# Attention kernel: the order and the place in memory of the direct key transfers

**Profile.** The page is one execution under the profiler, slowest core; times in us unless marked ns, Lnnn a source line. Parts: engine busy times, 40 slices in busy tenths (PEclk is TensorE's granted clock), DMA queues, the critical chain, the costliest instruction groups (busy, mean ns, idle before and its releaser), DMA issues.

```text
span 172.3 us, 3482 instructions; the slowest of 8 cores (166.9 to 172.3 us)
## 1 busy us (share of the span) xinstructions
PE 159.1 (92%) x1317; PEld 120.6 (70%) x1317; DVE 124.7 (72%) x336; ACT 82.0 (48%) x144; POOL 63.6 (37%) x62
## 2 busy tenths in 40 slices
PE   7889998999889999999894999999999999999980
PEld 2358686974867888899673777777777767778650
DVE  0598979999689985559993569797987969760144
ACT  3354444234527103602464656565666787667300
POOL 6162676124986602780006990660002222000000
PEclk9999999999999999999999699999999999999996
DMA  4999977016559998999999999960000000000003
GB/s 126 246 290 189 335 234 230 2 61 244 183 130 233 143 170 294 128 192 164 224 177 240 238 209 219 298 184 7 0 4 0 6 0 0 4 0 4 0 0 122
DMA packets 10511, 23.81 MB, mean 138 GB/s; under 512 B 1536, under 2 KB 1536, under 8 KB 9984
## 3 DMA queue, kind: packets, MB, share of 16 engines
q1 hardware_dynamic: 9824, 19.94, 50.7%
q0 software_dynamic: 384, 3.15, 8.4%
q10 hardware_dynamic: 288, 0.52, 0.9%
HBM read 14.69 MB, written 4.72 MB: 113 GB/s over the span
## 4 chain that ended last, share of the span: by engine, by line
PE 54%; DMA 19%; DVE 15%; ACT 5%; issue 3%; POOL 1%; SPq 1%; ACTq 0%; DVEq 0%; POOLq 0%
PE psum L701 12%; PE psum L739 11%; PE psum L808 10%; PE psum L777 10%; DMA region_k<-p_region 10%; DMA xt<-x_keys 5%; DMA w_raw<-w_k 4%; PE psum L780 2%; PE psum L837 2%; ACT p_region L609 2%; PE psum L792 2%; DVE xT L908 2%; PE psum L715 2%; POOL p_region L459 1%; DVE full L966 1%
## 5 line engine op out<-in xcount | busy, mean ns | idle before, releaser
L609 ACT ACTIVATE p_region<-psum 128x1024 f32<-128x1024 f32 (+1 forms) x48 | 37.6, 813 | 27.9 <-PE psum L780 25.3
L991 DVE CUSTOM_DVE_ANT_0 psum<-psum,causal 128x512 f32<-128x512 f32 x64 | 38.6, 644 | 0.0
L701 PE MATMUL psum<-region_k,xT 128*128 128x512 f32 x96 | 24.3, 402 | 0.0
L701 PE MATMUL psum<-region_v,xT 128*128 128x512 f32 x96 | 23.9, 399 | 0.0
L459 POOL TENSOR_TENSOR p_region<-full,p_region 128x512 fp32r<-128x512 f32 x12 | 15.5, 1312 | 20.9 <-DVE full L966 18.5
L808 PE MATMUL psum<-p_region,v_all 128*17 128x96 f32 (+7 forms) x512 | 20.2, 288 | 2.5 <-ACT p_region L609 2.5
L701 PEld LDWEIGHTS psum<-region_v,xT 128*128 128x128 f32 x96 | 17.7, 188 | 3.9
L701 PEld LDWEIGHTS psum<-region_k,xT 128*128 128x128 f32 x96 | 17.5, 188 | 4.1 <-DVE xT L908 0.4
L808 PEld LDWEIGHTS psum<-p_region,v_all 128*17 128x17 f32 x512 | 12.3, 97 | 10.5 <-issue 4.0
L995 DVE TENSOR_REDUCE top<-psum 128x1 f32<-128x512 f32 x16 | 11.0, 690 | 8.5 <-PE psum L739 8.5
L520 POOL TENSOR_TENSOR wo_split<-wo_raw,wo_split 128x512 fp32r<-128x512 f32 x4 | 5.1, 1284 | 26.4 <-ACT wo_split L646 26.4
(11 more groups left out here) (112 smaller groups left out, 311.4 us busy)
## 6 DMA issues: line engine op xcount, KB each, us to landing
k_scratch<-p_region SPq DMA_DIRECT2D x12, 256.0 KB, 2.8
xt<-x_keys SPq DMA_DIRECT2D x8, 256.0 KB, 7.6
qbd<-p_region SPq DMA_DIRECT2D x5, 256.0 KB, 9.5
w_raw<-w_v SPq DMA_DIRECT2D x1, 1024.0 KB, 10.9
w_raw<-w_q SPq DMA_DIRECT2D x1, 1024.0 KB, 8.6
w_raw<-w_z SPq DMA_DIRECT2D x1, 1024.0 KB, 7.6
qbd<-aux_q POOLq DMA_DIRECT2D x4, 256.0 KB, 10.1
q_scratch<-p_region SPq DMA_DIRECT2D x4, 256.0 KB, 8.1
```

Of the source, the lines that this page charges most:

```text
L609: act.activation(prob[n % NPROB][:, EXP_AT[e]:EXP_AT[e] + EXP_COLS[e]], src, ACT.Exp).then_inc(exp_done, 1)
L701: mm = pe.matmul(dst, xT[:, a, c, tokens], w_split[which][:, w, c, :], start=(j == 0 and c == 0), stop=(j == 2 and c == DC - 1))
L991: return v.tensor_tensor_reduce(src[:, cols], src[:, cols], causal[:, 2 * GK - w:2 * GK], 1.0, MASKED, ALU.add, ALU.max, t[:, 0, m:m + 1])
```

**Starting point.**

| part of `kT_split` | before | after |
|---|---|---|
| chunk 0 high, low | 2048, 4096 | 2048, 2560 |
| chunk 1 high, low | 2560, 4608 | 3072, 3584 |
| chunk 2 high, low | 3072, 5120 | 4096, 4608 |
| chunk 3 high, low | 3584, 5632 | 5120, 5632 |

**Task.**

```python
x  = hidden_states                        # (2, 1024, 512) fp32
xn = layernorm(x)
q, k, v = split(clip(xn @ w_qkv.T, -8, 8))
q, k = layernorm(q) * q_w + q_b, layernorm(k) * k_w + k_b     # over all 512 channels
scores = q @ k.T / 4 + alibi_slope[h] * (key - query)         # 32 heads of 16, causal
s = softmax(scores) @ v @ w_out.T
f = xn @ W.T + bias + lora(xn)            # 8 adapters of rank 16
out = x + s * silu(f)
```

**Patch.** The order of the axes of `kT_split` goes from (part, chunk) to (chunk, part). SyncE issues `place_k(1)` directly behind `place_k(0)`, ahead of the load of chunk 1's first half and of the four stores of chunks 2 and 3. The exponentials' waits follow the new places: (1,0) no longer waits for chunk 2's high store, (1,2) waits for that one instead of chunk 3's, and (2,0) takes over chunk 3's high store.

```diff
-        kT_split = ...rearrange("p (x c t) -> p x c t", x=2, c=DC)
+        kT_split = ...rearrange("p (c x t) -> p x c t", x=2, c=DC)
...
                 sp.wait_ge(job_out, job_number("K7") + 1)
                 place_k(0)
+                place_k(1)
                 load_k(1, slice(0, D), 1)
                 for u in range(2 * DC + 2, 3 * DC):
                     store_turned(u)
-                place_k(1)
...
                         act.wait_ge(t_lo, TURNS)
                         act.wait_ge(k_direct[1], k_landed(1))
+                    elif (n, e) == (1, 2):
                         act.wait_ge(stored[0][2], 32)
-                    elif (n, e) == (1, 2):
-                        act.wait_ge(stored[0][3], 32)
                     elif (n, e) == (2, 0):
                         act.wait_ge(stored[1][2], 32)
+                        act.wait_ge(stored[0][3], 32)
                     elif (n, e) == (2, 1):
                         act.wait_ge(stored[1][3], 32)
```

More of the change, by code:

```diff
@@ L192, in build @@
         at = KSLOTS * D
-        kT_split = p_region[:, at:at + 2 * DC * D].bitcast(F32R).rearrange("p (x c t) -> p x c t", x=2, c=DC)
+        kT_split = p_region[:, at:at + 2 * DC * D].bitcast(F32R).rearrange("p (c x t) -> p x c t", x=2, c=DC)
         assert at + 2 * DC * D <= NPROB * PROB_W
```

**Predicted.** TensorE was taken as the bound until it runs dry; 2.6 us of wait and about 1 us of clock return on core 5, core 3 then sets the slowest span, 2.8 us lower, giving 171.6 us, range 169.5 to 181.0.

**Outcome.** New time over old: 0.9864, so faster.

| | before | after |
|---|---|---|
| median of 18 executions (lowest, highest), us | 183.01 (173.7, 185.29) | 182.86 (171.4, 184.04) |
| profiled execution, its own time, us | 174.0 | 172.29 |
| span of its slowest core, us | 172.3 | 170.3 |

The ratio of the times is 0.9864, with a 95% interval of 0.9815 to 0.9914: the kernel is 1.4% faster. Both medians lie near 183 us because more than half of the executions of either kernel ran with some cores at a lower clock, and there the two kernels look alike; the ratio leaves those executions out.

The account below looks back on a forecast made before the run.

Parts of the forecast that it names:

- what was late: Pair 1's first exponential on core 5 waits 2.6 us for chunk 1's direct transfer, not for the store it also waits for.
- how much earlier the transfer lands: Chunk 1's direct transfer, issued some 3.5 us earlier, lands at least 3.5 us earlier, near 88 us, and the whole wait goes.
- 86 to 89: Stores go out 1.3 us later and may land near 86 to 89 us; needed after 91, so nothing counted.
- The way to a slower kernel: Direct transfers still take 16 us and delay the stores to near 97; time near 176 us; slower by over 2%: chance 0.05.
- The sum: Core 5 ends near 168.7 us; core 3 is then slowest at about 169.5; the slowest span falls 2.8 us.
- the wait of 2.6 us: Core 5 gets back the 2.6 us that pair 1's first exponential, and TensorE with it, waits.
- about 1 us of lowered clock: Core 5 also gets back about 1 us lost to its lowered clock, 0.982 against 0.994 and more elsewhere.
- The predicted slowest span: Core 3 becomes the slowest core: 170.1 us less its 0.4, or about 169.5 us, against 172.3 before.
- The predicted gain of 1.6%: The slowest core's span falls from 172.3 to 169.5 us, that is 2.8 us or 1.6%.
- the likeliest class: Whole kernel's time within 2% of before, chance 0.59, against 0.36 for faster and 0.05 for slower by over 2%.
- the time that the gain was taken off: The gain was taken off the kernel's undisturbed times, 174.0 and 174.78 us, giving about 171.6 us.

**Why the prediction was right in its mechanism and wrong in its time.**

**The main cause.** The 1.4% comes from where chunk 1's direct transfers stand in SyncE's queue. With the order changed and nothing else, the kernel took 0.9863 of the time before, as the whole change does with 0.9864; with the new places in `p_region` and the old order it took 1.0041. Behind the four stores the later of the two transfers landed 16.5 us after its issue, at 91.7 us, and pair 1's first exponential, due at 89.2, waited 2.6 us on the slowest core with TensorE behind it. Ahead of the stores it lands in 8.8 us, at 79.8, and the wait is gone on all eight cores.

**Right, with one line misread: what was late.** The prediction said that the exponential waited for the direct transfer and not for the chunk 2 store that stands in the same list, because all stores had landed by 84.04 us. At 84.04 only the first of chunk 3's two loads went out, which needs chunk 3's high store; the second waited for the low store. SyncE's queue on core 5 before:

```profile
80.07 1.60 SPq L341 DMA_DIRECT2D region_z<-k_scratch  x2
84.04 0.30 SPq L341 DMA_DIRECT2D region_v<-k_scratch  x1
...
87.41 0.30 SPq L341 DMA_DIRECT2D region_v<-k_scratch  x1
```

So the last store landed at 87.4 us. The conclusion holds all the same, because the store in the exponential's list is chunk 2's high one: it had landed by 80.07, when the load that waits for it went out. Taking this store out of the list by the new places alone left waits of 0.7 to 2.6 us on seven cores. Leaving it in, with the new order, cost nothing: on the slowest core of that run it had landed by 84.5 us, over 5 us before the exponential's turn.

**Right in sign, low in size: how much earlier the transfer lands.** The prediction counted the earlier issue alone, 3.5 us at the least. Measured on core 5 were 11.9 us for the later transfer, 4.2 of them from the issue and 7.7 from the shorter time to landing. It made no difference to the kernel's time, as 3.5 us would already have cleared the wait: 91.7 less 3.5 is ahead of 89.2. Put between the load and the stores, the transfers took 8.2 to 9.2 us; behind both, with the same places in memory, 13.5 to 15.6. So it is the four stores ahead, 1 MB, that cost 4 to 7 us, while the half megabyte of loads added about 1 us. The stores took over the delay (a median of 15.0 us instead of 9.1) and landed between 83.2 and 90.6 us, where the prediction had 86 to 89; no exponential came to wait for them. The way to a slower kernel, transfers that take 16 us wherever they stand, did not open. The Trainium skill ("DMA: Bandwidth & Descriptors", section "Queues, rings and completion order") states that each DMA engine takes up the descriptors of one issuing queue in ring order. The traces agree with it: 15.5 us behind the stores, 8.2 ahead of them, and the stores the other way round.

**The sum.** Two terms were predicted for core 5, the wait of 2.6 us and about 1 us of lowered clock. The clock's was 1.5: from 95 to 98 us TensorE ran at 0.51 of full speed and did 18 matmuls where a core at full clock did 35. So 4.1 us came back on this core. Missing from the sum was a pause of TensorE of 1.4 us near 105 us, which appears on two of eight cores after and on none before, where the two matmuls around it start 0.1 us apart on every core. Core 5 started its exponentials 0.4 us later in that execution. Together, 172.3 - 4.1 + 1.4 + 0.4 = 170.0 us, against a measured 170.3. The predicted slowest span was 169.5, from core 3, which hardly waits; but 170.1 less its wait of 0.4 is 169.7, and core 3 itself came to 168.6. That core 0, undisturbed, took just 169.5 is chance: its first exponential started at 87.3 us, 1.6 us later than before, and so late a start sets its span. Core 5 would have been at 168.9 without its pause. The slowest span fell by 2.0 us where 2.8 were predicted. The predicted gain of 1.6% lies inside the measured interval of 0.86 to 1.85%, and the likeliest class, within 2%, was right.

**The failed step: the time that the gain was taken off.** The prediction said 171.6 us with a range up to 181.0, and the measured median is 182.86. The step took the gain off the two lowest times at hand, 174.0 and 174.78 us, and set the upper end "high because the three times before already spread over 10 us", but below the median of those three, 183.55, and below two of them. The measured time of the kernel before is 183.01, where the gain of the change can't be seen; only in its lowest executions does it show, 171.4 against 173.7. A range for the median had to start from the median, 183.55 less nothing to 3 us, and would have held 182.86.

**Partly open: the pause.** The pause near 105 us always falls between the same two matmuls of the product of probabilities and V. It was there with the whole change (two cores of eight, 1.1 and 1.4 us), with the order alone (two cores, 1.0 and 1.1 us) and with the loads of w_out and of the residual rows held back until 114 us (three cores, 0.8 to 1.1 us); in the one profile with the transfers between load and stores it was on no core. The fixed place speaks for the instruction stream, and so do the recorded transfers of instructions. In all seven cases the matmul behind the pause starts 1.4 to 1.6 us after a 16 KB transfer of instructions ends, and on the 41 cores profiled without such a pause, over all six kernels, the same matmul starts 1.5 to 4.1 us after it. TensorE paused where that transfer started late. The Trainium skill ("Runtime: NRT & Kernel Launch", section "Instruction fetch mechanics") says that an engine's sequencer fetches its instructions in blocks through a DMA queue of its own, which is mostly hidden. The traces agree with it: ten such transfers a core, and at this one place a pause on seven of 48. Not shown are that this transfer holds just the instructions TensorE lacked, as no run moved it, and why it starts late on some cores; the loads of w_out and of the residual rows are not needed for it.

**What to carry to other kernels.**

When an instruction waits for several transfers, find out which one lands last before moving or removing any of them: here the new order in the queue gave the whole gain, and the new places in memory, which took a store out of the same list of waits, gave nothing. A row that merges several instructions tells when the first of them started, not the last: a load that goes out proves only that the one store it waits for has landed. Put the transfer with the nearest deadline ahead of bulk stores on the same queue, and look at the time from issue to landing of both, since moving it may halve one and add as much to the other. A short idle of TensorE can cost more than its length if the granted clock falls after it, as on one core of two here, so read matmuls done in the stretch behind a wait, not the wait alone.

**What the runs showed of the hardware.**

- Two 256 KB transfers from SBUF to SBUF took 11.9 to 15.6 us to land (median of the two, by core) with four 256 KB stores issued just ahead of them, and 7.5 to 9.2 us ahead of the stores, with or without two 256 KB loads in front.
- Core 5's TensorE stood idle for 2.55 us until 93.02 us; from 95 to 98 us its granted clock was 0.51 of 2.4 GHz, that is the level of 1.2 GHz, and it was back at 1.00 from 98. On core 7 of the same execution an idle of 2.34 us until 93.26 left the clock at 1.00. TensorE had been busy on both cores for 9.55 of the 10 us from 80 to 90.
- TensorE paused 0.8 to 1.4 us at one fixed place of the program on two or three of eight cores in three kernels, with nothing named that it waited for, and went on 1.4 to 1.6 us after a 16 KB transfer of instructions had ended; on 41 cores without the pause the same matmul started 1.5 to 4.1 us after it.
